# Attention over transposed tiles: two score banks, two pairs of banks for transposes, and copies of 1024 columns

## The chip, the cores and the metric

The kernel runs on one core of a Trainium2 chip. The metric is the device time of one launch in microseconds. A core has five engines that run their own instruction streams and meet through semaphores: TensorE (PE; weight loads are listed apart as PEld), VectorE (DVE), ScalarE (ACT), GpSimd (POOL) and SyncE (SP), which issues transfers here. Products of TensorE land in PSUM, which the kernel cuts into eight banks of 512 float32 columns on 128 partitions.

## The reference

Two layers on an input of 8 batches x 512 positions x 128 channels. The first (a state space layer and a mixture of experts) is not touched by the change. The second adds attention and a mixture of experts. Its attention is what matters here:

```
q, k, v = proj(Wq, bq), proj(Wk, bk), proj(Wv, bv)      # 16 heads of 8 channels
attn_scores = einsum('bhqd,bhkd->bhqk', q, k) / sqrt(8)
decay_mask  = einsum('hnqk,hn->hqk', dp ** |t_q - t_k|, softmax(mix_weights))
attn_probs  = softmax(attn_scores * decay_mask[None], axis=-1)
out = einsum('bhqk,bhkd->bhqd', attn_probs, v)           # then Wo, bo and the residual
```

## The kernel before, in words

The kernel is one program with stages that follow one another. The last stage is the attention. By then queries and keys lie in DRAM, split into bfloat16 parts that are stacked on 72 partitions (tiles `qx`, `kx`), the values lie in SBUF with a column of ones beside them (`vpad`), and the decay mask of every head lies in SBUF as a mirrored strip (`mask`).

The stage runs over 512 units, n = 0 to 511. A unit is 128 queries of one head of one batch against all 512 keys; a batch has 64 units. Every engine has a loop over n, written out by hand, and takes its steps in exactly that order:

- TensorE makes the score product S(n) (line 1803, bfloat16, 512 columns) into bank n % 3, once VectorE has finished with what stood there (`mx_ok`, line 1802).
- VectorE multiplies the scores by the mask and takes the maximum of each row in one instruction (line 1866, P(n)), into `sm[n % 4]`; a second short record reads the accumulator out, and `mx_ok` is counted with it.
- GpSimd turns the maximum's sign (line 1898), ScalarE takes Exp (line 1853) into `pr[n % 4]`, float32.
- TensorE transposes the unit's probabilities in four tiles of 128 x 128 (line 1822, T(n)); it does so BACK = 3 units late, so T(n-3) is issued after S(n). The four tiles fill one bank. Banks 3, 4 and 5 are taken in turn.
- The bank is moved to SBUF (`pT`, which is the storage `y_all`, two buffers of 8 units): units with even number by ScalarE (line 1835), with odd number by VectorE (line 1874), 512 columns each. ScalarE does so ahead of Exp(n), VectorE behind P(n), with n three units after the one moved.
- Every 8 units form a group. When its transposes have been moved, TensorE multiplies them with the values (line 1765) into banks 6 and 7, in two parts of 16 weight loads and products, at n = 13 and n = 17 past the group's first unit (PV_AT). So a part follows every S(n) with n % 4 = 1, ahead of T(n-3).

Four "extras" a batch share the turn of the transpose banks (list EXTRA): two "rows" (the sums turned back into rows, line 1776, then a reciprocal and a scaling by VectorE, lines 1879 and 1884), one "back" (line 1784, moved by ScalarE, line 1841) and one "out" (the output projection, line 1792, added to the residual by VectorE, line 1889). Their positions are 44, 76, 80 and 86 past the batch's first unit, all even. `extra_before(k)` counts the extras ahead of unit k, and `wait_read(use)` makes TensorE wait until the bank of an earlier use has been read.

SyncE loads `qx` and `kx` eight heads ahead; its loop is the same in both kernels.

Of the kernel before, what the change touches and what calls it, by code (L numbers as in the profile page):

```python
# [27 lines left out]
P = 128  # L28
NB, S, DM = 8, 512, 128
NT = S // P  # L30
# [137 lines left out]
def two_layers_kernel(nc, ins, out):  # L168
    ctx = ExitStack()
    with ctx:  # L170
# [1505 lines left out]
        with ExitStack() as work:  # L1676
# [31 lines left out]
                           [(64 * b + BACK_AT, "back", b) for b in range(NB)] +  # L1708
                           [(64 * b + OUT_AT, "out", b) for b in range(NB)])

            def extra_before(k):

                return sum(at <= k for at, _, _ in EXTRA)

            def bank_of(k):

                return banks[3 + (k + extra_before(k)) % 3]

            def bank_of_extra(x):

                return banks[3 + (EXTRA[x][0] + x) % 3]

            def moved_out(m):

                group, j, q = m // 8, m // 2 % 4, m % 2
                return pT[:, group % 2, j, :, q * P:(q + 1) * P], bank_of(m).rearrange("p (k c) -> p k c", k=NT)

            @block.sync
            def _(sp):
# [10 lines left out]
            @block.tensor  # L1740
            def _(pe):
                def wait_read(use):

                    for x, (at, what, i) in enumerate(EXTRA):
                        if at + x == use:
                            pe.wait_ge(D[{"rows": "att_ok", "back": "aT_ok", "out": "x_ok"}[what]], i + 1)
                            return
                    for m in range(max(0, use - len(EXTRA)), min(use + 1, LAST)):
                        if m + extra_before(m) == use:
                            pe.wait_ge(D["by_dve"] if m % 2 else D["by_act"], m // 2 + 1)  # L1750

                def weighted(group, part):

                    b, q = divmod(group, 8)
                    hh, half = q // 2, q % 2
                    if part == 0:
                        pe.wait_ge(D["by_act"], 4 * group + 4)
                        pe.wait_ge(D["by_dve"], 4 * group + 4)
                        if q == 0:
                            pe.wait_ge(vp_ok, b + 1)  # L1760
                        if q in (0, 4) and b:
                            pe.wait_ge(D["pv_ok"], 2 * b - 1 + q // 4)
                    for kt in (2 * part, 2 * part + 1):
                        for j in range(4):
                            i = pe.matmul(banks[6 + hh // 2][32 * j:32 * j + 32, half * 256:half * 256 + 256],  # L1765
                                          vpad[:, b % 2, kt, 4 * j + hh], pT[:, group % 2, j, kt],
                                          start=(kt == 0 and q in (0, 4)), stop=True, skip_group_check=True)
                    if part:
                        i.then_inc(D["pv_ps"], 1)

                def as_rows(x, i):

                    wait_read(EXTRA[x][0] + x - 3)
                    pe.wait_ge(D["pv_ok"], i + 1)
                    for t in range(NT):
                        ins_ = pe.transpose(bank_of_extra(x)[:, t * P:(t + 1) * P], pv[:, i % 2, t * P:(t + 1) * P], ident[:])  # L1776
                    ins_.then_inc(D["rows_ps"], 1)

                def turned_back(x, b):

                    wait_read(EXTRA[x][0] + x - 3)
                    pe.wait_ge(D["att_ok"], 2 * b + 2)
                    for t in range(NT):
                        i = pe.transpose(bank_of_extra(x)[:, t * P:(t + 1) * P], att[:, t], ident[:])  # L1784
                    i.then_inc(D["back_ps"], 1)

                def projected(x, b):

                    wait_read(EXTRA[x][0] + x - 3)
                    pe.wait_ge(D["aT_ok"], b + 1)  # L1790
                    for t in range(NT):
                        i = pe.matmul(bank_of_extra(x)[:, t * P:(t + 1) * P], aT[:, t * P:(t + 1) * P], w_att[:], start=True,  # L1792
                                      stop=True)
                    i.then_inc(D["y_ps"], 1)

                for n in range(LAST + LATE):
                    if n < LAST:
                        s, qt, h = unit(n)
                        if qt == 0 and s % 4 == 0:
                            pe.wait_ge(qk_in[s % AHEAD // 4], 128 * (s // AHEAD) + 128)  # L1800
                        if n >= 3:
                            pe.wait_ge(D["mx_ok"], n - 2)
                        pe.matmul(banks[n % 3], qx[:, s % AHEAD, qt * P:(qt + 1) * P], kx[:, s % AHEAD], start=True,  # L1803
                                  stop=True).then_inc(D["s_ps"], 1)
                    for part, at in enumerate(PV_AT):
                        if n % 8 == at % 8 and 0 <= (n - at) // 8 < GROUPS:
                            weighted((n - at) // 8, part)
                    k = n - BACK
                    for x, (at, what, i) in enumerate(EXTRA):
                        if at == k and what == "rows":  # L1810
                            as_rows(x, i)
                        if at == k and what == "back":
                            turned_back(x, i)
                        if at == k and what == "out":
                            projected(x, i)
                    if 0 <= k < LAST:
                        use = k + extra_before(k)
                        if use >= 3:
                            wait_read(use - 3)
                        pe.wait_ge(D["pr_ok"], k + 1)  # L1820
                        for kt in range(NT):
                            i = pe.transpose(bank_of(k)[:, kt * P:(kt + 1) * P], pr[:, k % 4, kt * P:(kt + 1) * P], ident[:])  # L1822
                        i.then_inc(D["t_ps"], 1)

            @block.scalar
            def _(act):
                nc.scalar.preload_act_table(ACT.Exp)
                for n in range(LAST + LATE):
                    m = n - BACK
                    if 0 <= m < LAST and m % 2 == 0:  # L1830
                        act.wait_ge(D["t_ps"], m + 1)
                        if m >= 16:
                            act.wait_ge(D["pv_ps"], m // 8 - 1)
                        into, of = moved_out(m)
                        nc.scalar.copy(into, of).then_inc(D["by_act"], 1)  # L1835
                    for x, (at, what, i) in enumerate(EXTRA):
                        if what == "back" and n == at + BACK:
                            act.wait_ge(D["back_ps"], i + 1)
                            if i:
                                act.wait_ge(D["y_ps"], i)  # L1840
                            nc.scalar.copy(turned_tiles(aT[:]), bank_of_extra(x).rearrange("p (t c) -> p t c", t=NT)).then_inc(D["aT_ok"], 1)  # L1841
                    for jj, at in enumerate(SUM_AT):
                        b, rest = divmod(n - at + 1, 64)
                        if rest == 0 and 0 <= b < NB:
                            act.wait_ge(D["pv_ps"], 8 * b + 4 * jj + 4)
                            if b:
                                act.wait_ge(D["rows_ps"], 2 * b - 1 + jj)
                            nc.scalar.copy(pv[:, jj], banks[6 + jj]).then_inc(D["pv_ok"], 1)  # L1848
                    if n < LAST:
                        act.wait_ge(D["sm_ok"], n + 1)  # L1850
                        if n >= 4:
                            act.wait_ge(D["t_ps"], n - 3)
                        nc.scalar.activation(pr[:, n % 4], sm[:, n % 4], ACT.Exp,  # L1853
                                             bias=nmx[:, n % 4:n % 4 + 1]).then_inc(D["pr_ok"], 1)

            @block.vector
            def _(dve):
                for n in range(LAST + LATE):
                    if n < LAST:
                        s, qt, h = unit(n)  # L1860
                        dve.wait_ge(D["s_ps"], n + 1)
                        if n >= 4:
                            dve.wait_ge(D["pr_ok"], n - 3)
                        dve.sem_inc(gap, 1)
                        first = (NT - 1 - qt) * P
                        nc.vector.tensor_tensor_reduce(sm[:, n % 4], banks[n % 3], mask[:, h, first:first + S], 1.0, -3e38,  # L1866
                                                       ALU.mult, ALU.max, mx[:, n % 4:n % 4 + 1]).then_inc(D["mx_ok"], 1)
                    m = n - BACK
                    if 0 <= m < LAST and m % 2:
                        dve.wait_ge(D["t_ps"], m + 1)  # L1870
                        if m >= 16:
                            dve.wait_ge(D["pv_ps"], m // 8 - 1)
                        into, of = moved_out(m)
                        nc.vector.tensor_copy(into, of).then_inc(D["by_dve"], 1)  # L1874
                    for x, (at, what, i) in enumerate(EXTRA):
                        if what == "rows" and n == at + BACK:
# [70 lines left out]
```

## Time and profile before

| | us |
|---|---|
| median of 3 runs | 1181.7 (1181.47 to 1183.45) |
| the profiled execution | 1181.1 |
| its span, first to last instruction | 1179.4 |
| TensorE busy | 1061.6 (90%) |
| VectorE busy | 981.7 (83%) |
| ScalarE busy | 761.8 (65%) |
| GpSimd busy | 296.0 (25%) |

The shares are means over all stages. The attention stage is the last 45% of the span. Idle time is listed before an instruction with what ended it; a line of the timeline gives start, length, engine, line, operation, output and inputs, and in brackets the idle time before it. The length of a VectorE or ScalarE instruction in the list is longer than the time until the next one can start.

### The profile page before, as it was taken

How to read it: one execution, taken by the hardware profiler on the slowest of the kernel's cores; microseconds unless marked ns; L12 is line 12 of the kernel's file. 1: busy time of each engine (PE TensorE's matmuls, PEld its weight loads, DVE VectorE, ACT ScalarE, POOL GpSimd, SP SyncE). 2: the span in 40 equal slices, each digit the busy share in tenths (PEclk: the TensorE clock that was granted, in tenths of full speed). 3: DMA queues.
4: the chain of work that ended last, by engine and by line, in shares of the span. 5: the costliest groups of instructions: out<-in, count | busy, mean ns of one | idle time of the engine just before them, and what ended most of it. 6: DMA issues, size and time to landing. Idle time of an engine off the chain costs nothing. (4 is left out here: it accounts for less than half of the span.)

```text
span 1179.4 us, 27398 instructions
## 1 busy us (share of the span) xinstructions
PE 1061.6 (90%) x8135; PEld 736.8 (62%) x8143; DVE 981.7 (83%) x3363; ACT 761.8 (65%) x1537; POOL 296.0 (25%) x757
## 2 busy tenths in 40 slices
PE   6999999969999946877768999999999999999997
PEld 4777777769766634454434666666666666666664
DVE  6777777759777656888887999999999999999996
ACT  3444444413455534445434999999999999999995
POOL 2444444540000054322400221222222222212211
PEclk9999999969999967799988999999999999999999
DMA  7411111110222213332332011111111111111110
GB/s 188 137 46 46 46 48 49 51 46 11 60 81 80 84 44 92 102 125 86 98 119 70 29 35 42 50 39 41 36 50 42 41 37 35 51 42 43 36 44 11
DMA packets 79668, 71.14 MB, mean 60 GB/s; under 512 B 11897, under 2 KB 73234, under 8 KB 79522
## 3 DMA queue, kind: packets, MB, share of 16 engines
q1 hardware_dynamic: 75026, 59.92, 16.5%
q0 software_dynamic: 4496, 9.45, 2.8%
q8 instruction: 70, 1.15, 0.4%
q14 instruction: 76, 0.62, 0.2%
HBM read 42.47 MB, written 26.87 MB: 59 GB/s over the span
## 5 line engine op out<-in xcount | busy, mean ns | idle before, releaser
L1853 ACT ACTIVATE pr<-sm,nmx 128x512 f32<-128x512 f32 x512 | 355.8, 721 | 37.0 <-POOL nmx L1898 32.2
L1866 DVE CUSTOM_DVE_ANT_0 sm<-bank,mask 128x512 f32<-128x512 f32 x512 | 341.0, 684 | 32.1 <-PE bank L1803 21.1
L1822 PE MATMUL bank<-ident,pr 128*128 128x128 f32 x2048 | 319.3, 278 | 9.6 <-ACT pr L1853 4.9
L1822 PEld LDWEIGHTS bank<-ident,pr 128*128 128x128 f32 x2048 | 235.2, 141 | 119.8 <-issue 86.6
L1898 POOL TENSOR_SCALAR nmx<-mx 128x1 f32<-128x1 f32 x512 | 106.6, 208 | 473.4 <-DVE mx L1866 400.4
L1803 PE MATMUL bank<-kx,qx 72*128 72x512 bf16 x512 | 196.3, 384 | 3.0 <-PEq L1307 3.0
L1874 DVE COPY y_all<-bank 128x512 f32<-128x512 f32 x256 | 175.6, 686 | 1.6 <-PE bank L1822 1.6
L1835 ACT COPY y_all<-bank 128x512 f32<-128x512 f32 x256 | 146.4, 572 | 6.7 <-PE bank L1822 5.8
L1765 PE MATMUL bank<-y_all,vpad 128*32 128x256 f32 x2048 | 136.8, 385 | 0.9 <-DVE y_all L1874 0.9
L1379 POOL DMA_INDIRECT ffn<-ys_d,slots x64 | 61.3, 958 | 248.6 <-POOLq L1000 159.4
L1430 PE MATMUL bank<-ew,x2T 128*128 128x512 f32 x128 | 71.7, 699 | 31.9 <-DVEq L1637 31.9
L1765 PEld LDWEIGHTS bank<-y_all,vpad 128*32 128x32 f32 x2048 | 53.7, 109 | 63.1 <-issue 41.1
L1161 ACT ACTIVATE sg<-bank 128x256 f32<-128x256 f32 x104 | 39.9, 383 | 70.1 <-PE bank L1097 36.0
L427 POOL DMA_INDIRECT xs_d<-xn_all,slots x64 | 67.5, 1054 | 47.8 <-DVE slots L776 30.7
L1634 DVE SCALAR_TENSOR_TENSOR x<-bank,gw,x 128x128 f32<-128x128 f32 x256 | 69.0, 341 | 6.4 <-PE bank L1430 5.7
L1097 PE MATMUL bank<-w,xT_s 128*128 x144 | 73.8, 594 | 0.0
L1430 PEld LDWEIGHTS bank<-ew,x2T 128*128 128x128 f32 x128 | 25.9, 214 | 66.0 <-DVEq L1637 38.5
L1176 DVE COPY xT_s<-bank 128x128 f32<-128x128 f32 x104 | 30.1, 289 | 40.9 <-PE bank L1081 40.7
L1803 PEld LDWEIGHTS bank<-kx,qx 72*128 72x128 bf16 x512 | 50.0, 98 | 5.0 <-issue 4.0
L1121 PEld LDWEIGHTS bank<-w,eoT 128*128 128x128 f32 x288 | 38.0, 191 | 22.2 <-issue 22.2
L1256 DVE TENSOR_TENSOR eo<-sg,bank 128x256 f32<-128x256 f32 x104 | 43.6, 419 | 3.2 <-ACT sg L1161 2.1
L1121 PE MATMUL bank<-w,eoT 128*128 x288 | 44.1, 276 | 1.1 <-ACT eoT L1153 1.1
(293 smaller groups left out, 1646.7 us busy)
## 6 DMA issues: line engine op xcount, KB each, us to landing
qx<-q_d SPq DMA_DIRECT2D x128, 72.0 KB
kx<-k_d SPq DMA_DIRECT2D x128, 72.0 KB
mask<-mirror_d SPq DMA_DIRECT2D x16, 448.0 KB, 5.0
q_d<-parts SPq DMA_DIRECT2D x40, 128.0 KB
xr<-xs_d SPq DMA_DIRECT2D x72, 64.0 KB, 1.8
ys_d<-yo SPq DMA_DIRECT2D x72, 64.0 KB, 1.7
xs_rows_d<-xs SPq DMA_DIRECT2D x8, 512.0 KB
k_d<-parts SPq DMA_DIRECT2D x24, 128.0 KB
```

Source lines behind the costliest of these rows:

```text
L1097: ins_ = pe.matmul(banks[k % 3], xT_s[:, k % 4], w13[:, bass.ds(slot[k], 1)].rearrange("p a m h -> p (a m h)"), start=True, stop=True)
L1121: ins_ = pe.matmul(banks[4 + k % 2][:, 0:DM], by[:, k % 3, m * P:(m + 1) * P], w, start=(m == 0), stop=(m == 1))
L1430: i = pe.matmul(banks[2 * (t % 2) + j][:], x2T[:, t * P:(t + 1) * P], ew[:, 4 * j:4 * j + 4].rearrange("p e o -> p (e o)"), start=True, st ...
L1634: i = own2.did(nc.vector.scalar_tensor_tensor(xt, banks[2 * j + e // 4][:, (e % 4) * P:(e % 4 + 1) * P], gw[:, t, e:e + 1], xt, ALU.mult, ...
L1765: i = pe.matmul(banks[6 + hh // 2][32 * j:32 * j + 32, half * 256:half * 256 + 256], vpad[:, b % 2, kt, 4 * j + hh], pT[:, group % 2, j, k ...
L1803: pe.matmul(banks[n % 3], qx[:, s % AHEAD, qt * P:(qt + 1) * P], kx[:, s % AHEAD], start=True, stop=True).then_inc(D["s_ps"], 1)
L1822: i = pe.transpose(bank_of(k)[:, kt * P:(kt + 1) * P], pr[:, k % 4, kt * P:(kt + 1) * P], ident[:])
L1835: nc.scalar.copy(into, of).then_inc(D["by_act"], 1)
L1853: nc.scalar.activation(pr[:, n % 4], sm[:, n % 4], ACT.Exp, bias=nmx[:, n % 4:n % 4 + 1]).then_inc(D["pr_ok"], 1)
L1866: nc.vector.tensor_tensor_reduce(sm[:, n % 4], banks[n % 3], mask[:, h, first:first + S], 1.0, -3e38, ALU.mult, ALU.max, mx[:, n % 4:n % 4 ...
L1874: nc.vector.tensor_copy(into, of).then_inc(D["by_dve"], 1)
L1898: nc.gpsimd.tensor_scalar(nmx[:, n % 4:n % 4 + 1], mx[:, n % 4:n % 4 + 1], -1.0, None, ALU.mult).then_inc(D["sm_ok"], 1)
```

## The change

The eight banks are dealt out anew. Scores take banks 0 and 1 (before 0, 1 and 2). Transposes take two pairs of banks, 2 with 3 and 4 with 5: units 2p and 2p+1 form pair p and fill the two banks of a pair. An extra takes the first bank of a pair, and its turn. A pair is moved in one instruction of 1024 columns: even pairs by ScalarE, odd pairs by VectorE. The move is issued when both units have been transposed, at n = 2p + 4: by ScalarE ahead of Exp(n), by VectorE behind P(n). S(n) waits for the maximum of unit n-2 (before n-3). The first transposes of a pair wait until the pair two uses earlier has been read. Matrix products, their number, their order on TensorE, Exp and masked products stay as they are.

```diff
-            def extra_before(k):
+            PAIRS = LAST // 2
+            def use_of(p):
+                return p + sum(at <= 2 * p for at, _, _ in EXTRA)
+            def use_of_extra(x):
+                return EXTRA[x][0] // 2 + x
             def bank_of(k):
-                return banks[3 + (k + extra_before(k)) % 3]
+                return banks[2 + 2 * (use_of(k // 2) % 2) + k % 2]
...
-            def moved_out(m):
-                group, j, q = m // 8, m // 2 % 4, m % 2
-                return pT[:, group % 2, j, :, q * P:(q + 1) * P], bank_of(m).rearrange("p (k c) -> p k c", k=NT)
+            def moved_out(p):
+                first = 2 + 2 * (use_of(p) % 2)
+                both = psum[:, first * 512:(first + 2) * 512]
+                return (pT[:, p // 4 % 2, p % 4].rearrange("p k (q c) -> p k q c", q=2),
+                        both.rearrange("p (q k c) -> p k q c", q=2, k=NT))
...
-                        pe.wait_ge(D["by_act"], 4 * group + 4)
-                        pe.wait_ge(D["by_dve"], 4 * group + 4)
+                        pe.wait_ge(D["by_act"], 2 * group + 2)
+                        pe.wait_ge(D["by_dve"], 2 * group + 2)
...
-                        if n >= 3:
-                            pe.wait_ge(D["mx_ok"], n - 2)
-                        pe.matmul(banks[n % 3], ...
+                        if n >= 2:
+                            pe.wait_ge(D["mx_ok"], n - 1)
+                        pe.matmul(banks[n % 2], ...
...
-                        use = k + extra_before(k)
-                        if use >= 3:
-                            wait_read(use - 3)
+                        use = use_of(k // 2)
+                        if k % 2 == 0 and use >= 2:
+                            wait_read(use - 2)
...
                 # VectorE, behind the masked product of unit n (ScalarE: the same with even pairs, ahead of Exp)
-                    m = n - BACK
-                    if 0 <= m < LAST and m % 2:
-                        dve.wait_ge(D["t_ps"], m + 1)
-                        if m >= 16:
-                            dve.wait_ge(D["pv_ps"], m // 8 - 1)
-                        into, of = moved_out(m)
+                    p, rest = divmod(n - BACK - 1, 2)
+                    if rest == 0 and 0 <= p < PAIRS and p % 2:
+                        dve.wait_ge(D["t_ps"], 2 * p + 2)
+                        if p >= 8:
+                            dve.wait_ge(D["pv_ps"], p // 4 - 1)
+                        into, of = moved_out(p)
                         nc.vector.tensor_copy(into, of).then_inc(D["by_dve"], 1)
```

## Rows read from the trace of the kernel before

**Rows 1.** The page: TensorE's granted clock in 40 slices, tenths.
```profile
PEclk9999999969999967799988999999999999999999
```
**Rows 2.** Windows of the attention stage: length, busy us (instructions), clock, DMA share, GB/s.
```profile
700.00:800.00 100.00, 98.53 (x908) 65.19 (x906) 93.44 (x251) 91.64 (x152) 21.13 (x101) 1.00 0.13 40
1000.00:1100.00 100.00, 98.26 (x904) 64.54 (x902) 93.78 (x253) 91.97 (x151) 22.11 (x106) 1.00 0.13 43
```
**Rows 3.** Groups by line and shape, 700 to 1150 us: busy, mean ns | idle before.
```profile
L1853 ACT ACTIVATE pr<-sm,nmx 128x512 f32<-128x512 f32 x439 | 305.1, 721 | 30.6 <-POOL nmx L1898 26.7
L1866 DVE CUSTOM_DVE_ANT_0 sm<-bank,mask 128x512 f32<-128x512 f32 x439 | 292.6, 684 | 25.6 <-PE bank L1803 15.4 <-ACT pr L1853 4.8 <-issue 0.4
...
L1803 PE MATMUL bank<-kx,qx 72*128 72x512 bf16 x440 | 167.8, 381 | 0.0
L1874 DVE COPY y_all<-bank 128x512 f32<-128x512 f32 x219 | 150.2, 686 | 0.0
L1835 ACT COPY y_all<-bank 128x512 f32<-128x512 f32 x220 | 125.8, 572 | 6.4 <-PE bank L1822 5.7
```
**Rows 4.** Timeline of four units, 902.9 to 907.6 us.
```profile
903.10 0.38 PE L1803 MATMUL bank<-kx,qx 72*128 72x512 bf16 x1
...
903.41 1.07 PE L1765 MATMUL bank<-y_all,vpad 128*32 128x256 f32 x16
...
904.41 0.66 PE L1822 MATMUL bank<-ident,pr 128*128 128x128 f32 x4
...
904.90 0.38 PE L1803 MATMUL bank<-kx,qx 72*128 72x512 bf16 x1
...
905.12 0.60 PE L1822 MATMUL bank<-ident,pr 128*128 128x128 f32 x4
...
905.50 0.69 DVE L1866 CUSTOM_DVE_ANT_0 sm<-bank,mask 128x512 f32<-128x512 f32 x1
905.56 0.38 PE L1803 MATMUL bank<-kx,qx 72*128 72x512 bf16 x1
...
906.12 0.69 DVE L1874 COPY y_all<-bank 128x512 f32<-128x512 f32 x1
...
906.72 0.68 DVE L1866 CUSTOM_DVE_ANT_0 sm<-bank,mask 128x512 f32<-128x512 f32 x1
906.73 0.63 PE L1822 MATMUL bank<-ident,pr 128*128 128x128 f32 x4
...
907.19 0.38 PE L1803 MATMUL bank<-kx,qx 72*128 72x512 bf16 x1
```
**Rows 5.** Timeline at the stage's start, where a score product waits for VectorE.
```profile
643.23 0.08 DVE L1866 DVE_READ_ACCUMULATOR2_ANT mx<- 128x1 f32 x1
...
643.37 0.10 PEld L1803 LDWEIGHTS bank<-kx,qx 72*128 72x128 bf16 x1 [1.00 <-DVE mx L1866]
```
**Rows 6.** Chain of waits: the first and last of seven "out" steps, one each batch.
```profile
732.09 1.09 PE bank L1792 x8
...
1126.16 1.09 PE bank L1792 x8
```
**Rows 7.** Groups of the whole span: copies out of PSUM of other widths.
```profile
L1176 DVE COPY xT_s<-bank 128x128 f32<-128x128 f32 x104 | 30.1, 289 | 40.9 <-PE bank L1081 40.7
L1153 ACT COPY eoT<-bank 128x256 f32<-128x256 f32 x72 | 26.8, 372 | 22.2 <-PE bank L1107 20.4
```
**Rows 8.** The score products by source line: ns min/median/max, first and last start.
```profile
L1803 PE MATMUL bank<-kx,qx x512: 380/381/635, 641.8 to 1164.4; 72*128 72x512 bf16 x171
```
**Rows 9.** Windows of the stage before the attention.
```profile
480.00:485.00 5.00, 4.19 (x15) 2.03 (x15) 3.89 (x23) 1.77 (x5) 0.00 (x0) 1.00 0.00 0
590.00:595.00 5.00, 0.58 (x2) 0.17 (x1) 4.53 (x22) 0.41 (x2) 0.00 (x0) 0.81 0.87 309
595.00:600.00 5.00, 5.00 (x12) 2.83 (x13) 4.10 (x19) 2.14 (x5) 0.00 (x0) 0.50 0.00 1
```
**Rows 10.** Timeline: transposes and a score product at the clock's low level.
```profile
644.55 1.11 PE L1822 MATMUL bank<-ident,pr 128*128 128x128 f32 x4 [0.57 <-ACT pr L1853]
...
645.45 0.64 PE L1803 MATMUL bank<-kx,qx 72*128 72x512 bf16 x1
```

More of the change, by code:

```diff
@@ L1709, in two_layers_kernel @@
                            [(64 * b + OUT_AT, "out", b) for b in range(NB)])
-            def extra_before(k):
-                return sum(at <= k for at, _, _ in EXTRA)
+            PAIRS = LAST // 2
[3 more added lines that the diff above has]
+                return EXTRA[x][0] // 2 + x
             def bank_of(k):
-                return banks[3 + (k + extra_before(k)) % 3]
+                return banks[2 + 2 * (use_of(k // 2) % 2) + k % 2]
             def bank_of_extra(x):
-                return banks[3 + (EXTRA[x][0] + x) % 3]
-            def moved_out(m):
-                group, j, q = m // 8, m // 2 % 4, m % 2
-                return pT[:, group % 2, j, :, q * P:(q + 1) * P], bank_of(m).rearrange("p (k c) -> p k c", k=NT)
+                return banks[2 + 2 * (use_of_extra(x) % 2)]
+            def moved_out(p):
[3 more added lines that the diff above has]
+                        both.rearrange("p (q k c) -> p k q c", q=2, k=NT))
             @block.sync
@@ L1744, in wait_read @@
                     for x, (at, what, i) in enumerate(EXTRA):
-                        if at + x == use:
+                        if use_of_extra(x) == use:
                             pe.wait_ge(D[{"rows": "att_ok", "back": "aT_ok", "out": "x_ok"}[what]], i + 1)
                             return
-                    for m in range(max(0, use - len(EXTRA)), min(use + 1, LAST)):
-                        if m + extra_before(m) == use:
-                            pe.wait_ge(D["by_dve"] if m % 2 else D["by_act"], m // 2 + 1)
+                    for p in range(max(0, use - len(EXTRA)), min(use + 1, PAIRS)):
+                        if use_of(p) == use:
+                            pe.wait_ge(D["by_dve"] if p % 2 else D["by_act"], p // 2 + 1)
                 def weighted(group, part):
@@ L1771, in as_rows @@
                 def as_rows(x, i):
-                    wait_read(EXTRA[x][0] + x - 3)
+                    wait_read(use_of_extra(x) - 2)
                     pe.wait_ge(D["pv_ok"], i + 1)
@@ L1779, in turned_back @@
                 def turned_back(x, b):
-                    wait_read(EXTRA[x][0] + x - 3)
+                    wait_read(use_of_extra(x) - 2)
                     pe.wait_ge(D["att_ok"], 2 * b + 2)
@@ L1787, in projected @@
                 def projected(x, b):
-                    wait_read(EXTRA[x][0] + x - 3)
+                    wait_read(use_of_extra(x) - 2)
                     pe.wait_ge(D["aT_ok"], b + 1)
@@ L1800, in _ @@
                             pe.wait_ge(qk_in[s % AHEAD // 4], 128 * (s // AHEAD) + 128)
-                        if n >= 3:
-                            pe.wait_ge(D["mx_ok"], n - 2)
-                        pe.matmul(banks[n % 3], qx[:, s % AHEAD, qt * P:(qt + 1) * P], kx[:, s % AHEAD], start=True,
+                        if n >= 2:
+                            pe.wait_ge(D["mx_ok"], n - 1)
+                        pe.matmul(banks[n % 2], qx[:, s % AHEAD, qt * P:(qt + 1) * P], kx[:, s % AHEAD], start=True,
                                   stop=True).then_inc(D["s_ps"], 1)
@@ L1828, in _ @@
                 for n in range(LAST + LATE):
-                    m = n - BACK
-                    if 0 <= m < LAST and m % 2 == 0:
-                        act.wait_ge(D["t_ps"], m + 1)
-                        if m >= 16:
-                            act.wait_ge(D["pv_ps"], m // 8 - 1)
-                        into, of = moved_out(m)
+                    p, rest = divmod(n - BACK - 1, 2)
+                    if rest == 0 and 0 <= p < PAIRS and p % 2 == 0:
+                        act.wait_ge(D["t_ps"], 2 * p + 2)
+                        if p >= 8:
+                            act.wait_ge(D["pv_ps"], p // 4 - 1)
+                        into, of = moved_out(p)
                         nc.scalar.copy(into, of).then_inc(D["by_act"], 1)
@@ L1865, in _ @@
                         first = (NT - 1 - qt) * P
-                        nc.vector.tensor_tensor_reduce(sm[:, n % 4], banks[n % 3], mask[:, h, first:first + S], 1.0, -3e38,
+                        nc.vector.tensor_tensor_reduce(sm[:, n % 4], banks[n % 2], mask[:, h, first:first + S], 1.0, -3e38,
                                                        ALU.mult, ALU.max, mx[:, n % 4:n % 4 + 1]).then_inc(D["mx_ok"], 1)
-                    m = n - BACK
-                    if 0 <= m < LAST and m % 2:
-                        dve.wait_ge(D["t_ps"], m + 1)
-                        if m >= 16:
-                            dve.wait_ge(D["pv_ps"], m // 8 - 1)
-                        into, of = moved_out(m)
+                    p, rest = divmod(n - BACK - 1, 2)
+                    if rest == 0 and 0 <= p < PAIRS and p % 2:
+                        dve.wait_ge(D["t_ps"], 2 * p + 2)
+                        if p >= 8:
+                            dve.wait_ge(D["pv_ps"], p // 4 - 1)
+                        into, of = moved_out(p)
                         nc.vector.tensor_copy(into, of).then_inc(D["by_dve"], 1)
```

## Prediction

> **What bounds the kernel now.** The change touches the attention stage alone, so I first read where that stage lies. Its score products run from 641.8 to 1164.4 us, 522.6 us for 512 of them [rows 8], and a short drain follows. The windows then show three engines that are all nearly full: of 100 us TensorE (PE) is busy 98.5, VectorE (DVE) 93.4, ScalarE (ACT) 91.6, at a granted clock of 1.00, the 2.4 GHz level [rows 1, 2]. The groups by line give the prices [rows 3]. Last I read the timeline of four units [rows 4], because the work of TensorE repeats by four: a probability-by-value group (W, line 1765) follows every score product S(n) with n = 1 mod 4. In that timeline TensorE goes from one W to the next in 4.09 us, with S at 903.10, 904.90, 905.56, one more, and 907.19. So TensorE sets the pace, with VectorE close behind. One batch is 64 units and shows as 65.7 us between two output projections [rows 6]; seven such distances differ by less than 0.1 us. The reader is to see that a little slack between the engines exists, and that it lives in the banks: S(n) may run up to three products ahead of VectorE.
>
> Write P(n) for the masked product of unit n (line 1866), T(n) for its four transposes (line 1822), C for the copy that VectorE makes after P(n). Names by n mod 4: the copy 906.12 follows P2 (905.50), and S1 of the next period is 907.19.
>
> **Part 1: fewer, longer copies.** 256 copies of 512 columns on VectorE become 128 of 1024, and the same on ScalarE. A 512 copy holds VectorE for 0.60 us (906.12 to the next product at 906.72 [rows 4]) though it is listed with 686 ns. Its price per column: 686 ns at 512 and 289 ns at 128 [rows 3, 7] give 1.03 ns a column, so a 1024 copy is 0.53 us longer, and holds VectorE for 0.60 + 0.53 = 1.13 us. The bound above is two fixed parts, 1.21 us. No row shows a read across two banks; I take 1.13, by the nearest row, which is the same copy. VectorE so saves 0.08 us per four units, ScalarE some 0.1. Over 128 periods that is about 10 us of engine time. Where TensorE sets the pace at 98.5%, at most a part of it would come out.
>
> **Part 2: the copy moves behind one product and waits for two tiles.** C now stands after P2 of every period only (n = 4i+2; ScalarE's after Exp(4i+3)). It waits for T of unit 4i-1, which TensorE issues directly after S2. S2 to the end of that T is 0.22 + 0.60 = 0.82 us (S 904.90, T 905.12 [rows 4]), and P2 ends 1.21 us after S2. So this wait is hidden, with 0.39 us to spare. Queued behind C on VectorE is P3, and that is what matters below.
>
> **Part 3: two score banks in place of three.** S(n) now waits for P(n-2), before for P(n-3). For S1 that is P3 of the period before, the product that stands behind the long copy. The legs of this loop, S2 to S2:
> S2 to P2, 0.60 us (904.90 to 905.50, a start directly after its score product [rows 4]). P2 to C, 0.61 (905.50 to 906.12, rounded). C to P3, 1.13 (above). P3 to S1: the product up to its accumulator read 0.61, that read 0.08, release to the weight load 0.06 (643.31 to 643.37, the one place where TensorE waits for a product now [rows 5]), the load 0.10 that no longer lies beside other work: 0.85. S1 to the next S2, 1.80 (903.10 to 904.90: S1, W of 1.00, T [rows 4]), since TensorE works in order and W and T are queued behind the waiting S1.
> Sum: 0.60 + 0.61 + 1.13 + 0.85 + 1.80 = 4.99, taken as 5.00 us for four units. Today the same S1 is released by P2: 905.50 + 0.85 = 906.35, and it starts at 907.19, so 0.84 us of slack covers that loop. The change adds 0.61 + 1.13 = 1.74 us to it. The cover is gone.
>
> Do the other loops stay below 5.00? VectorE alone: 4 x 0.61 + 1.13 = 3.57. TensorE alone: 3.83 (its 4.09 less the 0.26 us or so that it waits ahead of T at 906.73). S0 is released by P2 at 0.60 + 0.85 = 1.45 after S2, wanted at 1.32, and P0 needs it only by 2.36: no cost. ScalarE: its long copy is 572 ns + 512 columns at 0.78 ns [rows 3, 7] = 0.97 us. It stands before Exp of unit 4i, whose T is wanted 0.66 us after the next S2; it comes within 0.1 us of that, and S0 has 0.9 us of slack behind it. The wait on S2 before T's bank pair is for a copy that ended over 2 us earlier. All of these are hidden under 5.00.
>
> **Part 4: extras.** Each batch has two "rows", one "back" and one "out" step in the transpose banks. With two pairs, a tile behind "rows" or "back" waits for the pair just before it, that is for C: it ends at 0.60 + 0.61 + 1.22 = 2.43, T at 2.49, then T 0.44, S0 0.22, T 0.44 and some 0.06 of loads not hidden: S1 at 3.65 in place of 3.19, 0.46 late. "Out" puts its 1.09 us [rows 6] between S1 and S2, all on the path. Up to the last S there are 22 of the first kind and 7 of the second: 22 x 0.46 + 7 x 1.09 = 17.8 us.
>
> **The sum.** From the first S to the last: 511 / 4 = 127.75 periods x 5.00 = 638.8; extras 17.8; the first three periods have no W, -3.0; the clock is at its 1.2 GHz level for the first six microseconds, +1.8 (two periods' worth of 0.9 us, from T of 1.11 us and S of 0.64 us against 0.60 and 0.38 [rows 4, 10]). Together 655.4 against 522.6, so +132.8. The drain's last pair is copied at once, 0.53 us later. Profiled execution: 1181.1 + 133.3 = 1314.4 us; it lies 0.6 us under the median of the runs, so 1315 us.
>
> **A rule weighed.** Rows first: VectorE is at 93 of 100 us [rows 2], and a copy has a fixed part of about 0.07 us in its hold. The Trainium skill, "Perfetto Trace Analysis", section "Optimizing Scalar/DVE Operations", says two things here: larger operations help throughput when the engine is saturated, and where such an engine is not saturated but makes another one idle, shorter instructions let work finish sooner. By the first sentence alone the stage would lose up to 10 us; by the second the long copy is the bubble's cause. The same page, "Identifying Performance Opportunities", takes a gap that repeats as a sign that buffers ran out. I side with the second, as the release times above have it.
>
> **Rivals.** (B) *The slack holds, faster.* The loop decides only if C's hold exceeds a point: S1 is due on TensorE 2.29 us after S2 (904.90 to 907.19), and 0.60 + 0.61 + 0.85 = 2.06 are spent without C. C would have to hold VectorE for under 0.23 us, or P3 would have to overtake it. Then the fixed parts come out, at most to TensorE's own 3.83 us against (65.7 - 2.4) / 16 = 3.96 a period (2.4 is what the extras take of TensorE now, 3 x 0.44 + 1.09): 0.08 x 128 = 10 us, 1171 us. For it speaks the full VectorE; against it, the order of the code and 1.13 against 0.23. (C) *The clock falls.* After the change TensorE stands idle for about 0.9 us before each S1, and is busy some 4.1 of 5.0 us. In the stage before, 4.19 busy of 5 us kept 1.00, whereas 0.58 of 5 was followed by 0.50 [rows 9]. If it fell for good, S1 to S2 would take about 3.4, S2 to P2 0.86, the load 0.15: +1.9 us a period, 243 us, 1558 us; half the time, 1437. The Trainium skill, "TensorE: Matmul & The Clock Gate", Part 4, has it that transposes do not count as busy in the same way, which would make this likelier here; the stage before is full of them and kept 1.00. (D) *The transposes wait for the pair before each time, not only behind extras*, should the pairs not alternate as I read: the 0.46 us then comes every period, 59 us, 1374 us. The indices of pairs speak against it. That the change does not do what it says (S1 released early) would look like B.
>
> **How the numbers follow.** Forecast 0.84; B 0.04, of which 0.01 ends within 0.2%, about what a measurement of this kernel tells from no change; C 0.06; D 0.04; something slower that I did not name 0.02. So faster 0.03, same 0.01, slower 0.96. Bounds around 1315: the long copy 1.21, +10; release to load up to 0.12, +8; the load hidden after all, -13; the "rows" and "back" delays none or double, -10 or +10. That is 1292 to 1343; all rivals lie outside and hold 0.16.
>
> **What would show it.** Right: S1 waits for VectorE's product 128 times, for some 0.9 us each; the period is 5.0 us and a batch 82.6 (16 x 5.00 + 3 x 0.46 + 1.09); PE busy falls from 98.5 to about 82 of 100, DVE to about 72, clock 1.00; the copy of 1024 columns is listed with 1.22 us; the chain of waits gains VectorE's product and copy. Wrong: no wait of S1, a clock below 1.00, a copy of another length, or a stage in which ScalarE's Exp releases what TensorE waits for.

## The result and the profile after

The changed kernel takes 1302.3 us (median of 4 runs, 1300.8 to 1304.4), the kernel before 1181.6 in the same series: a ratio of 1.1028 (95% interval 1.1014 to 1.1041). It is slower by a tenth, inside the stated range (1292 to 1343) and 13 us under the predicted 1315.

The page of the kernel after, its first part, then groups of lines 1811, 1882 and 1843:

```profile
span 1302.6 us, 26639 instructions
PE 1078.7 (83%) x8135; PEld 742.6 (57%) x8143; DVE 985.4 (76%) x3235; ACT 749.3 (58%) x1409; POOL 295.9 (23%) x757
PEclk9999999699999589898899999999999999999999
...
L1811 PE MATMUL bank<-kx,qx 72*128 72x512 bf16 x512 | 196.6, 384 | 92.1 <-DVE mx L1874 89.1
...
L1882 DVE COPY y_all<-bank 128x1024 f32<-128x1024 f32 x128 | 156.1, 1220 | 1.9 <-PE bank L1830 1.9
...
L1843 ACT COPY y_all<-bank 128x1024 f32<-128x1024 f32 x128 | 127.3, 995 | 0.6 <-PE bank L1830 0.6
```

VectorE and ScalarE work about as long as before for the same columns; the span has grown by 123.2 us. The score product, whose group had no idle time between 700 and 1150 us before [rows 3], now has 89.1 us of it behind VectorE's product. The windows of the stage, in the columns of [rows 2]:

```profile
700.00:800.00 100.00, 83.26 (x744) 53.92 (x742) 76.35 (x185) 72.49 (x103) 17.57 (x84) 1.00 0.10 33
1100.00:1200.00 100.00, 82.24 (x737) 53.21 (x735) 76.36 (x186) 72.52 (x104) 17.38 (x83) 1.00 0.10 34
```

No engine is near full any more. All three have come down together, at an unchanged clock of 1.00: the sign of a loop that passes through several engines and waits in each. Who waited for whom (us in total, times, longest):

```profile
DVE sm L1874 <- PE bank L1811: 135.0, 128, 1.1
PEld bank L1811 <- DVE mx L1874: 114.4, 106, 1.2
PE bank L1811 <- DVE mx L1874: 89.1, 105, 0.9
PEld bank L1830 <- DVE y_all L1882: 27.5, 22, 1.3
```

TensorE waits for VectorE, and VectorE for TensorE, each about once in every four units. One turn, in the timeline:

```profile
920.56 0.38 PE L1811 MATMUL bank<-kx,qx 72*128 72x512 bf16 x1
...
921.16 0.69 DVE L1874 CUSTOM_DVE_ANT_0 sm<-bank,mask 128x512 f32<-128x512 f32 x1 [1.10 <-PE bank L1811]
...
921.78 1.22 DVE L1882 COPY y_all<-bank 128x1024 f32<-128x1024 f32 x1
...
922.91 0.68 DVE L1874 CUSTOM_DVE_ANT_0 sm<-bank,mask 128x512 f32<-128x512 f32 x1
...
923.66 0.39 PE L1811 MATMUL bank<-kx,qx 72*128 72x512 bf16 x1 [0.84 <-DVE mx L1874]
...
923.98 1.07 PE L1773 MATMUL bank<-y_all,vpad 128*32 128x256 f32 x16
...
924.98 0.66 PE L1830 MATMUL bank<-ident,pr 128*128 128x128 f32 x4
...
925.48 0.38 PE L1811 MATMUL bank<-kx,qx 72*128 72x512 bf16 x1
```

Read it from the top: S2, P2 0.60 us later, the long copy 0.62 later, P3 1.13 later, S1 0.75 later (released by P3), then W, T and the next S2, 1.82 later. That is 4.92 us for four units. The corresponding turn before, from S1 at 903.10 to S1 at 907.19 [rows 4], took 4.09 us, and S1 waited for nothing in it. The output projections of two batches (chain of waits; [rows 6] before) now stand 81.1 us apart, before 65.7:

```profile
752.02 1.09 PE bank L1800 x8
833.15 1.09 PE bank L1800 x8
```

### The profile page after: what moved, and what is told of

Its sections match the earlier page's. It is cut to its first block and busy times, and to the rows that moved or that the text cites. A ratio compares the mean times of both kernels' runs of the same rounds, so it can differ in the third digit from the quotient of the medians.

```text
span 1302.6 us, 26639 instructions
## 1 busy us (share of the span) xinstructions
PE 1078.7 (83%) x8135; PEld 742.6 (57%) x8143; DVE 985.4 (76%) x3235; ACT 749.3 (58%) x1409; POOL 295.9 (23%) x757
## 3 DMA queue, kind: packets, MB, share of 16 engines
q8 instruction: 69, 1.13, 0.4%
## 5 line engine op out<-in xcount | busy, mean ns | idle before, releaser
L1830 PE MATMUL bank<-ident,pr 128*128 128x128 f32 x2048 | 319.0, 278 | 23.9 <-DVE y_all L1882 22.3
L1830 PEld LDWEIGHTS bank<-ident,pr 128*128 128x128 f32 x2048 | 238.7, 141 | 126.1 <-issue 73.3
L1811 PE MATMUL bank<-kx,qx 72*128 72x512 bf16 x512 | 196.6, 384 | 92.1 <-DVE mx L1874 89.1
L1882 DVE COPY y_all<-bank 128x1024 f32<-128x1024 f32 x128 | 156.1, 1220 | 1.9 <-PE bank L1830 1.9
L1843 ACT COPY y_all<-bank 128x1024 f32<-128x1024 f32 x128 | 127.3, 995 | 0.6 <-PE bank L1830 0.6
```

The source lines that it names most:

```text
L1811: pe.matmul(banks[n % 2], qx[:, s % AHEAD, qt * P:(qt + 1) * P], kx[:, s % AHEAD], start=True, stop=True).then_inc(D["s_ps"], 1)
```

## The experiments

The theory: the loop S2, P2, long copy, P3, S1, W, T, S2 sets the period. Rivals: the longer wait for two tiles costs; reading across two banks is slow; the banks alone or the long copy alone make the loss. Ratios are to the kernel before in the same series, whose median was 1179.7 to 1180.7 us.

**W behind S3.** Nothing of the change is undone; the value products leave the loop.

```diff
-            PV_AT = (13, 17)
+            PV_AT = (15, 19)
```

> The changed kernel with the value products W issued two units later, behind S(n) with n mod 4 = 3 in place of 1 (PV_AT 15 and 19 for 13 and 17). Two score banks, the long copies and every instruction stay. Theory (the loop P3, S1, W, T, S2, P2, long copy, P3 sets the period): W leaves the loop, which then takes 0.60 + 0.62 + 1.13 + 0.75 + 0.66 = 3.76 us, less than TensorE's own 3.83, so the stage goes back to about TensorE's pace: 1178 us, between 1168 and 1190, and S1 waits for almost nothing. Rival 1 (two score banks, or long copies, cost time wherever W stands): stays within 10 us of 1302. Rival 2 (the copy's wait for both transposed tiles is what costs): stays at 1302, since that wait is untouched.

Measured: 1187.4 us, ratio 1.0059 (1.0042 to 1.0075). Two numbers give back 115 of the 121 us. Two score banks, long copies and the wait for two tiles are all still there, so none of them is worth more than a few us by itself. The trace still has one repeated wait of TensorE's products: behind the output projection the transposes wait for ScalarE's copy, 7 times between 700 and 1140 us, 1.0 us each.

**W behind S3, output projection two units later.** That wait is taken away.

```diff
-            OUT_AT = 64 + 22
+            OUT_AT = 64 + 24
```

> The changed kernel with the value products behind S3, as in the run of that name, and the output projection moved by two units (88 for 86), since the transposes behind it there waited 1.0 us a batch for ScalarE's copy. Theory: 8 x 1.0 us less than the 1187.4 of that run, 1179, between 1174 and 1184: the kernel before and this one equal within their measurement. Rival (the wait is only shifted): stays at 1187.

Measured: 1182.4 us (10 runs), ratio 1.0019 (1.0005 to 1.0033), 5 us less than the run above where 8 were worked out, and inside the stated range. The wait is gone from the trace between 700 and 1140 us. TensorE is as busy as before the change. The window in the columns of [rows 2]:

```profile
700.00:800.00 100.00, 98.95 (x904) 66.04 (x903) 94.78 (x226) 86.72 (x127) 21.10 (x101) 1.00 0.12 40
```

One period of 3.83 us in its timeline, between two score products S3 that have W behind them (many others take 4.11 us, as 3.83 and 4.10 alternated before the change):

```profile
899.70 0.38 PE L1811 MATMUL bank<-kx,qx 72*128 72x512 bf16 x1
...
903.53 0.38 PE L1811 MATMUL bank<-kx,qx 72*128 72x512 bf16 x1
```

**Parity of the pairs exchanged.** VectorE's long copy stands between P0 and P1. ScalarE takes the odd pairs, and TensorE's wait for a pair is exchanged likewise; both are left out below.

```diff
-                    if rest == 0 and 0 <= p < PAIRS and p % 2:        # VectorE
+                    if rest == 0 and 0 <= p < PAIRS and p % 2 == 0:
...
```

> The changed kernel with the pairs dealt the other way: VectorE moves the even pairs, behind the product of n mod 4 = 0, ScalarE the odd ones. Theory: the long copy no longer stands between P2 and P3, so the loop takes 0.60 + 0.62 + 0.75 + 1.82 = 3.79 us; the copy lies between P0 and P1, where the scores of n mod 4 = 1 are waited for anyway. By hand the period is some 3.9 us, and extras wait for ScalarE's copy: 1185 us, between 1172 and 1205. Rival (the cost is the length of the copy or the second bank as such, in any place): 1302, within 10.

Measured: 1211.7 us, ratio 1.0269 (1.0252 to 1.0286); 91 us of the loss go, so the long copy costs most of it only where it stands between P2 and P3. But the figure was 27 us too low, and the range missed by 7. Two sizes were too small. Two periods without an extra take 8.03 us, so one takes 4.02 for the 3.9 worked out, which makes some 15 us. And the transposes behind "rows" and "back" steps wait for ScalarE's copy for 1.0 us each; the rest was not taken apart.

```profile
920.14 0.38 PE L1811 MATMUL bank<-kx,qx 72*128 72x512 bf16 x1
...
928.17 0.38 PE L1811 MATMUL bank<-kx,qx 72*128 72x512 bf16 x1
...
PE bank L1830 <- ACT y_all L1843: 21.5, 22, 1.2
```

**Two score banks alone**, in the kernel before. VectorE's product reads `banks[n % 2]` accordingly.

```diff
-                        if n >= 3:
-                            pe.wait_ge(D["mx_ok"], n - 2)
-                        pe.matmul(banks[n % 3], ...
+                        if n >= 2:
+                            pe.wait_ge(D["mx_ok"], n - 1)
+                        pe.matmul(banks[n % 2], ...
```

> The kernel before with only one part of the change: two score banks for three (one bank is then unused); copies of 512 columns as before. Theory: the loop closes here as well, with a copy hold of 0.60: 0.60 + 0.62 + 0.60 + 0.75 + 1.82 = 4.39 us against 3.95 now, 16 x 0.43 a batch, 8 batches: +55 us, 1237, between 1222 and 1247. Rival (the long copy alone makes the loss, banks nothing): 1182. Rival (the banks alone make it all): 1302.

Measured: 1222.7 us, ratio 1.0359 (1.0342 to 1.0376), 14 us under the figure and just inside the range. The period is the one worked out; from its timeline:

```profile
921.25 0.38 PE L1803 MATMUL bank<-kx,qx 72*128 72x512 bf16 x1
...
922.47 0.69 DVE L1874 COPY y_all<-bank 128x512 f32<-128x512 f32 x1
...
923.07 0.68 DVE L1866 CUSTOM_DVE_ANT_0 sm<-bank,mask 128x512 f32<-128x512 f32 x1
...
923.82 0.39 PE L1803 MATMUL bank<-kx,qx 72*128 72x512 bf16 x1 [0.30 <-DVE mx L1866]
...
925.63 0.38 PE L1803 MATMUL bank<-kx,qx 72*128 72x512 bf16 x1
```

921.25 to 925.63 is 4.38 us for 4.39. Most of the 14 us, 12 of them, are in the extras: a batch is 71.0 us (809.46 to 880.48 between output projections), that is 16 x 4.38 + 0.9, where I had added 2.4. That is less than the output projection alone, so here a "rows" or "back" step falls into TensorE's idle time and costs nothing.

**Half of VectorE's copy**, in the changed kernel. The kernel leaves out the other tile of every odd pair, so it does less than the reference asks for; it is there for its time alone.

```diff
-                        nc.vector.tensor_copy(into, of).then_inc(D["by_dve"], 1)
+                        nc.vector.tensor_copy(into[:, :, 0], of[:, :, 0]).then_inc(D["by_dve"], 1)
```

> The changed kernel with VectorE's copy cut to one of the two tiles, 512 columns; the other tile of each odd pair is left out. Banks, waits, places and ScalarE's copies stay. Theory: the loop takes 0.60 + 0.62 + 0.60 + 0.75 + 1.82 = 4.39 us for 4.92, and with extras partly hidden, as in the kernel before with two score banks, the same 71.0 us a batch: 1223 us, between 1215 and 1235, equal to that kernel within some 6 us. Rival (waiting for both tiles, or the pairs of banks, costs by itself): clearly above that kernel's 1222.7.

Measured: 1235.1 us, ratio 1.0473 (1.0456 to 1.0491), at the upper edge of the range and 12 us over the figure. The period is 4.38 us here too, but the two kernels are 12 us apart, not 6. A batch is 72.6 us for 71.0: with pairs, the transposes behind an extra wait for the pair just before, 18 times between 700 and 1140 us. So the step from 512 to 1024 columns in VectorE's copy alone makes 67 us of the loss (1302.3 - 1235.1), 128 x 0.54 = 69 by the periods; two score banks make 43; pairs of banks, with ScalarE's long copies, the rest, some 11, mostly behind the extras (1.6 us a batch). These shares hold with W in its old place only: with W behind S3 all of them but a few us were gone.

**The long copy split in two**, both in its place.

```diff
-                        nc.vector.tensor_copy(into, of).then_inc(D["by_dve"], 1)
+                        nc.vector.tensor_copy(into[:, :, 0], of[:, :, 0])
+                        nc.vector.tensor_copy(into[:, :, 1], of[:, :, 1]).then_inc(D["by_dve"], 1)
```

> The changed kernel with VectorE's copy of 1024 columns cut into two of 512, both in the place of the one. Theory: only the hold of VectorE between P2 and P3 counts, 2 x 0.60 = 1.20 for 1.13: +0.07 to 0.08 us x 128 = +10 us, 1312, between 1308 and 1316. Rival (an instruction that reads across two banks is slow by itself): it gets faster than 1302, down to 1237 at most.

Measured: 1314.2 us, ratio 1.1134 (1.1113 to 1.1154), 12 us above the changed kernel for the 10 worked out. Neither the length of the instruction nor the crossing of banks is at fault. Only how long VectorE is held at that place counts. In the chain of waits two value products W in a row stand 4.98 us apart, against a period of 4.92 with one copy:

```profile
875.97 1.00 PE bank L1773 x16
880.95 1.00 PE bank L1773 x16
```

That is 0.06 us, or 8 us over the stage; the two profiled executions are 9.7 us apart, the medians 12. It also shows the saving that the change aims at: it is real, some 10 us, and would be had only where VectorE's hold is on the path.

**A third score bank.** The value products are gathered in bank 6 alone, which leaves bank 7 for scores. The edits of the value products and of VectorE's operand are left out below.

```diff
-                        if n >= 2:
-                            pe.wait_ge(D["mx_ok"], n - 1)
-                        pe.matmul(banks[n % 2], ...
+                        if n >= 3:
+                            pe.wait_ge(D["mx_ok"], n - 2)
+                        pe.matmul(banks[(0, 1, 7)[n % 3]], ...
...
```

> The changed kernel with three score banks again (0, 1 and 7). Bank 7 is had by gathering all value products in bank 6, which is emptied between the halves of a batch. The long copies, their places and W's stay. Theory: S1 is released by P2 as before, the loop is gone, the period goes back to some 3.95 us. But behind rows and back steps the transposes wait for the long copy of the pair just before, now on an uncovered path: 1.17 us for 0.44, three times a batch. 16 x 3.95 + 1.09 + 3 x 1.17 = 67.8 us a batch against 65.7: 1197 us, between 1187 and 1207. Rival (the long copy behind its product costs by itself): 1302 or not far below. Rival (the fixed parts saved now come out): below 1180.

Measured: 1257.7 us, ratio 1.0655 (1.0637 to 1.0673). This is a miss by 50 us: undoing the bank count gives back only 45. S1 waits for VectorE no more, but something else is late. Two turns in the timeline:

```profile
924.54 0.38 PE L1811 MATMUL bank<-kx,qx 72*128 72x512 bf16 x1
...
925.76 1.22 DVE L1882 COPY y_all<-bank 128x1024 f32<-128x1024 f32 x1
...
926.90 0.68 DVE L1874 CUSTOM_DVE_ANT_0 sm<-bank,mask 128x512 f32<-128x512 f32 x1
...
928.04 0.72 ACT L1861 ACTIVATE pr<-sm,nmx 128x512 f32<-128x512 f32 x1 [1.02 <-POOL nmx L1906]
...
928.67 0.99 ACT L1843 COPY y_all<-bank 128x1024 f32<-128x1024 f32 x1
...
929.57 1.95 ACT L1861 ACTIVATE pr<-sm,nmx 128x512 f32<-128x512 f32 x3
...
930.40 0.42 PEld L1830 LDWEIGHTS bank<-ident,pr 128*128 128x128 f32 x4 [1.10 <-ACT y_all L1843]
930.43 0.63 PE L1830 MATMUL bank<-ident,pr 128*128 128x128 f32 x4 [0.73 <-ACT pr L1861]
...
931.86 1.07 PE L1773 MATMUL bank<-y_all,vpad 128*32 128x256 f32 x16
...
933.36 0.38 PE L1811 MATMUL bank<-kx,qx 72*128 72x512 bf16 x1
```

S2, P2, long copy, P3, then Exp of unit 3, ScalarE's long copy, Exp of unit 0, its transposes (TensorE waits for them here), S0, S1, W, T, S2: 924.54 to 933.36, 8.82 us for two periods, 4.41 each. It is a second loop, with both long copies in it. Its 8.82 us are less than two turns of the first loop, 9.84, so it could not show there. By the period the miss is accounted for: (4.41 - 3.95) x 128 = 59 us, of 61 between the figure and the measurement.

Is it the single bank for the value products instead? They wait for it, but little, 7.0 us in all:

```profile
PE bank L1773 <- ACT pv L1856: 7.0, 15, 0.8
```

**The same with "rows" and "back" two units later** (46, 78 and 82).

```diff
-            EXTRA = sorted([(64 * b + at, "rows", 2 * b + jj) ...
-            BACK_AT = 64 + 16
+            EXTRA = sorted([(64 * b + at + 2, "rows", 2 * b + jj) ...
+            BACK_AT = 64 + 18
```

> The last kernel with the rows and back steps moved by two units (46, 78 and 82 for 44, 76 and 80), so that the pair ahead of them is one of ScalarE's, whose copy has long ended. Theory: the three waits of 0.7 us a batch go: 3 x 0.73 x 8 = 17 us less than the last kernel, about 1180, between 1172 and 1186. Rival (extras cost nothing there): equal to the last kernel.

Measured: 1262.7 us, ratio 1.0696 (1.0678 to 1.0714), 5 us slower than without, and a miss by 83 us of the figure. The premise, a period of 3.95 us, was wrong, and the waits were only exchanged. Behind the extras the 22 waits of the transposes for VectorE's copy (22.3 us) went to none, and those for ScalarE's copy rose from 7 (5.1 us) to this:

```profile
PE bank L1830 <- ACT y_all L1843: 24.2, 29, 1.2
```

**The same third bank, ScalarE's copy behind Exp(n).**

```diff
 # ScalarE, in iteration n
-   copy of pair p;  Exp(n)
+   Exp(n);  copy of pair p
```

> The kernel with three score banks and long copies that ran at 1257.7, where ScalarE now issues its long copy behind Exp(n), not ahead of it. Theory of the second loop: there P3, late behind VectorE's copy, feeds Exp(3), then ScalarE's copy of 0.9 us, then Exp(0), whose transposes TensorE waits for ahead of S0, S1 and W; worked out it takes 8.8 us for two periods. Taking the copy out of it leaves 7.9, 3.95 a period: the batch is 67.8 us plus a wait of W for VectorE's copy of some 0.25 us once in two periods, 1197 to 1213, I say 1205. Rival (VectorE's long copy delays the probabilities whatever ScalarE does; or the single bank for the value products is at fault): within 8 us of 1257.7.

Measured: 1258.5 us, ratio 1.0665 (1.0649 to 1.0681): no effect, where 1205 had been expected. The timeline points at the reason:

```profile
927.70 1.34 ACT L1854 ACTIVATE pr<-sm,nmx 128x512 f32<-128x512 f32 x2 [1.02 <-POOL nmx L1906]
...
928.94 0.99 ACT L1862 COPY y_all<-bank 128x1024 f32<-128x1024 f32 x1
...
929.98 0.66 PE L1830 MATMUL bank<-ident,pr 128*128 128x128 f32 x4 [0.64 <-ACT y_all L1862]
```

The transposes of unit 0 need two things of ScalarE: their Exp, and the copy that frees their pair of banks (filled two pairs earlier). Both stand one after the other, so their order doesn't matter; the one that comes last releases TensorE. So ScalarE's order is not the lever, and the pair of banks is a second way through the same two instructions. This reading rests on the trace; no run took the pair of banks out of it.

**That edit in the changed kernel**, with its two score banks and nothing else changed.

> The changed kernel with that one edit, ScalarE's copy behind Exp(n). Theory: with two score banks the first loop (4.92 us) lies above the second (4.4 us a period), so nothing changes: 1302, within 3. Rival (ScalarE's order sets the changed kernel's period, too): clearly faster.

Measured: 1305.9 us, ratio 1.1063 (1.1046 to 1.1080), 3.6 us above the changed kernel where 3 were allowed. It is no gain: the first loop binds, with TensorE's 105 waits for VectorE's product as before (89.4 us for 89.1). The steady period is 4.92 us in both. 64 units take 81.6 us for 81.1, so what was lost lies around the extras; its cause stays open.

**A third bank and W behind S3**, with the projection at 88.

> Three score banks, long copies, W behind S3 and the output projection at 88. Theory: with W behind S3 both loops are below TensorE's pace with two score banks already, so the third adds little: 1176, between 1168 and 1183, against 1182.4 with two. Rival (two score banks still cost with W there): below 1170.

Measured: 1180.9 us (10 runs), ratio 1.0003 (0.9994 to 1.0012). With W behind S3 the third score bank is worth 1.5 us at most, and the intervals of the two ratios overlap. Where W stands decides for both loops. The single bank for the value products is in this kernel too, and W does not wait for it here.

**W behind S3, projection at 88, and ScalarE's copy behind Exp(n).**

> Two score banks, long copies, W behind S3, output projection at 88, and ScalarE's copy behind Exp(n). In the run without the last edit TensorE still waits for Exp at 46 transposes, 17 us of weight-load idle in 440 us. Theory: Exp comes 0.9 us earlier once in four units, and those waits go: 1170, between 1162 and 1180, faster than the kernel before. Rival (the copy that comes later is waited for instead): 1182 or more.

Measured: 1185.4 us, ratio 1.0045 (1.0031 to 1.0059): 3 us slower than without the last edit, for the rival. Between 700 and 1140 us the transposes' weight loads now wait 35.5 us for ScalarE's copy (79 times), which they did not without that edit; their wait for Exp, 16.6 us there, did not go either (19.3 us here):

```profile
PEld bank L1830 <- ACT y_all L1862: 35.5, 79, 0.7
```

No version ran faster than the kernel before.

## Why the prediction was right, and where it was off

- *The loop of Part 3* is as it was worked out, leg by leg: S2 to P2 0.60 (0.60), P2 to the copy 0.62 (0.61), the copy's hold 1.13 (1.13), S1 to S2 1.82 (1.80). Moving W or the long copy out of it takes most of the loss away (115 and 91 of 121 us); splitting or halving the copy changes the time by the hold it adds or removes.
- *The mis-sized term* is the last leg, P3 to S1: 0.85 predicted, 0.75 measured (922.91 to 923.66). I added 0.10 for a weight load "that no longer lies beside other work". A score product that waits is listed from the release on, together with its load, and VectorE's next product follows it by 0.61 us, as after any other. In the changed kernel:

```profile
923.66 0.10 PEld L1811 LDWEIGHTS bank<-kx,qx 72*128 72x128 bf16 x1 [1.07 <-DVE mx L1874]
...
924.27 0.69 DVE L1874 CUSTOM_DVE_ANT_0 sm<-bank,mask 128x512 f32<-128x512 f32 x1
```

  The trace before had it; beside the load of [rows 5] stands:

```profile
643.37 0.61 PE L1803 MATMUL bank<-kx,qx 72*128 72x512 bf16 x1
```

  The bounds had this case ("the load hidden after all, -13").
- *The sum.* Of the leg's 0.10 us, 0.08 are left in the period, 4.92 for 5.00: two other legs were 0.01 and 0.02 longer than said, and the sum had been rounded up by 0.01. 127.75 x 0.08 = 10.2 us. The stage took 643.1 us from first to last score product, where 655.4 had been added up:

```profile
L1811 PE MATMUL bank<-kx,qx x512: 376/382/634, 642.8 to 1285.9; 72*128 72x512 bf16 x171
```

  So the period is most of the 12.3 us; 2 us more are in the small terms. The profiled execution was 10.0 us under its forecast (1304.4 for 1314.4) and the median 12.7; the difference is which of the four runs was profiled.
- *The extras of Part 4*: 81.1 - 16 x 4.92 = 2.4 to 2.5 us a batch, for 2.47. The waits agree: TensorE waits 105 times for a product and 22 times for the long copy, 127 of the 128 periods; in the 22, S1 comes so late that P3 is done. The prediction had named 128 waits of some 0.9 us beside its own 22 extras; it is 105 of 0.85. Its 82.6 us for a batch was a slip, as its terms give 82.5. In the kernel with two banks alone, "rows" and "back" cost nothing, so these delays come with the pairs of banks.
- *Part 2* held: VectorE's copy waits 1.9 us in all for its transposes.
- *"All of these are hidden under 5.00"* was true, but I had sized the chain through ScalarE only against 5.00 us. Its own length, 4.4 us, was not worked out. For the forecast it didn't matter. For rival B it did: had the first loop had slack, the kernel would not have come to 1171 us but, as far as the kernel with three banks tells, to something like its 1257.7.
- *Rivals*: C didn't come, the clock stayed 1.00 with TensorE busy 82 to 83 of 100 us, and transposes made up much of it (319.0 us, line 1830). The prediction's remark that the stage before "is full of them" was wrong: the matmuls of 480 to 485 us, the window it went by, hold no transpose. D didn't come: 22 waits for the pair before, not 128.
- *The rule weighed.* Of the two sentences of the Trainium skill, "Perfetto Trace Analysis", section "Optimizing Scalar/DVE Operations", the trace agrees with the diagnosis of the second (a long instruction that idles others), with 67 us for 512 more columns. Its remedy, breaking the instruction up, does not help here by itself: two copies of 512 in the same place took 12 us more. The second copy has to stand behind another product, or W has to leave the loop.
- *Shares*: TensorE 82 predicted, 82 to 83 measured; VectorE 72 predicted, 76 measured, since the list's durations overlap (a 1024 copy is listed with 1.22 us and holds 1.13). ScalarE's copy: 995 ns listed for 0.97.

## What to carry to other kernels

Before a buffer is taken away from one engine to lengthen another's instruction, write down the loop that closes through that buffer, with every instruction that is queued behind each wait, and compare its length with the present period. Here two changes, each of which looks small, fell on one loop, and a third thing in it, 1 us of unrelated work queued behind the wait, was free to stand elsewhere. When the loop has been found, work out the next longest as well: taking the first away with a third score bank paid only as far as that one.

## What the runs showed of the hardware

A copy out of PSUM of 1024 columns over two banks takes VectorE 1220 ns and ScalarE 995 ns, against 686 and 572 for 512 columns in one bank [rows 3]: 1.04 and 0.83 ns for each further column, where narrower copies in one bank gave 1.03 and 0.78 [rows 3, 7]. So crossing banks shows no cost on VectorE, and at most 0.03 us a copy on ScalarE. The input rows jump between the banks every 128 columns in it. Two 512 copies in place of one lengthened the period by 0.06 us, for the 0.07 to 0.08 worked out from [rows 3, 7]. In the changed kernel the granted clock was 0.50, the 1.2 GHz level, from 646 to 648 us, at the stage's start; from 660 us on it was 1.00, the 2.4 GHz level, while TensorE was idle for about 0.9 us out of every 4.9.
